# Attention scores of a pair of tiles in one run of eight tiles, values in one run, transposes without a zeros matmul ahead

**Profile.** One profiled execution on the slowest core, in us unless ns is written; L12 is line 12 of the kernel. 1 busy time (PEld: TensorE's weight loads), 2 busy tenths in 40 slices (PEclk: granted clock), 3 DMA queues, 4 the chain that ended last, 5 costly groups with the idle time before them and its releaser, 6 DMA issues.

```text
span 322.7 us, 5970 instructions; the slowest of 8 cores (318.7 to 322.7 us)
## 1 busy us (share of the span) xinstructions
PE 291.8 (90%) x2039; PEld 180.6 (56%) x2039; DVE 228.6 (71%) x644; ACT 167.6 (52%) x422; POOL 105.6 (33%) x150
## 2 busy tenths in 40 slices
PE   7598999999969989998988999999999999989691
PEld 2355545555647868876455666766766454434230
DVE  1478547777698766769679576487596449899966
ACT  2347645453257443331664575888768373738150
POOL 7252176435133000134214040222100074757560
PEclk9999999999989999999999999999998799999968
DMA  6995000000000000000000000000000000000000
GB/s 152 301 351 207 0 2 1 0 2 0 3 0 1 1 2 0 2 0 1 0 2 2 0 3 2 1 2 2 3 2 0 2 1 2 0 16 1 16 2 33
DMA packets 2290, 9.02 MB, mean 28 GB/s; under 512 B 260, under 2 KB 1284, under 8 KB 1836
## 3 DMA queue, kind: packets, MB, share of 16 engines
q1 hardware_dynamic: 1972, 7.98, 7.9%
q10 hardware_dynamic: 288, 0.66, 0.7%
HBM read 8.12 MB, written 0.52 MB: 27 GB/s over the span
## 4 chain that ended last, share of the span: by engine, by line
PE 60%; DVE 26%; ACT 6%; issue 6%; DMA 2%; DVEq 0%; ACTq 0%
PE psum L62 9%; PE psum L921 7%; PE psum L1416 7%; PE psum L1252 4%; PE psum L1200 3%; PE psum L951 3%; PE psum L534 3%; PE psum L549 3%; PE psum L1181 2%; DVE at_nm L1314 2%; PE psum L533 2%; PE psum L222 2%; DVE le_prod L1472 2%; DMA pack_first<-in_first 2%; DVE r_pre L810 2%
## 5 line engine op out<-in xcount | busy, mean ns | idle before, releaser
L62 PE MATMUL psum<-idle_zeros 128*128 128x512 bf16 x195 | 58.4, 400 | 8.8 <-DVE se_rest L981 2.5
L1416 PE MATMUL psum<-pack_last,r_xT 128*128 128x512 f32 x80 | 43.1, 673 | 3.3 <-DVE le_prod L1472 2.9
L921 PE MATMUL psum<-r_xT,pack_late 128*128 128x256 f32 x128 | 33.4, 386 | 0.9 <-DVE se_hid L972 0.9
L62 PEld LDWEIGHTS psum<-idle_zeros 128*128 128x128 bf16 x195 | 17.8, 102 | 27.7 <-issue 7.7
L1416 PEld LDWEIGHTS psum<-pack_last,r_xT 128*128 128x128 f32 x80 | 15.7, 212 | 19.1 <-issue 13.7
L921 PEld LDWEIGHTS psum<-r_xT,pack_late 128*128 128x128 f32 x128 | 23.7, 193 | 4.2 <-DVE se_hid L972 1.3
L1138 ACT ACTIVATE at_prob<-at_prob 128x512 f32<-128x512 f32 x32 | 20.0, 626 | 8.9 <-DVE at_prob L1318 8.6
L1404 ACT ACTIVATE le_prod<-psum,r_rw 128x128 f32<-128x128 f32 x64 | 17.8, 368 | 13.0 <-DVE r_rw L802 9.5
L1439 POOL TENSOR_TENSOR le_acc<-le_prod 128x512 f32<-128x512 f32 x8 | 10.1, 1266 | 42.7 <-ACT le_prod L1404 27.1
L1143 ACT ACTIVATE at_pT<-psum 128x512 f32<-128x512 f32 x32 | 19.0, 592 | 8.6 <-PE psum L1181 8.4
L1472 DVE TENSOR_TENSOR le_prod<-psum,r_rw 128x512 f32<-128x512 f32 x24 | 16.2, 687 | 10.2 <-PE psum L1416 9.6
(11 more groups left out here) (226 smaller groups left out, 593.8 us busy)
## 6 DMA issues: line engine op xcount, KB each, us to landing
pack_late<-in_late SPq DMA_DIRECT2D x1, 2924.0 KB, 20.9
pack_last<-in_last SPq DMA_DIRECT2D x1, 1400.5 KB, 24.4
ctx_rows<-in_ctx_rows SPq DMA_DIRECT2D x1, 1024.0 KB, 11.0
x<-in_x SPq DMA_DIRECT2D x4, 128.0 KB, 6.2
ctx_tokens<-in_ctx SPq DMA_DIRECT2D x1, 512.0 KB, 21.7
out<-x SPq DMA_DIRECT2D x4, 128.0 KB, 1.7
pack_mid<-in_mid SPq DMA_DIRECT2D x1, 431.0 KB, 8.2
pack_early<-in_early ACTq DMA_DIRECT2D x1, 392.0 KB, 6.7
```

Source lines behind the costliest of these rows:

```text
L62: pe.matmul(bank.ap, self.zeros[:, :], self.zeros[:, :].unsqueeze(1).to_broadcast([P, 4, P]), start=True, stop=True)
L921: mm = pe.matmul(bank.ap[:, TOK * half:TOK * half + TOK], w1[:, half, unit, :], xT[:, TOK * k:TOK * k + TOK], start=True, stop=True)
L1416: pe.matmul(bank.ap, xT[:, P * n:P * n + P], we[:, c, :], start=True, stop=True).then_inc(e_ready, 1)
```

**Old kernel.**

| | before |
|---|---|
| median of 3 runs | 325.62 us (324.67 to 327.47) |
| the profiled execution's own time | 324.69 us |
| its span on the slowest core | 322.7 us |
| TensorE busy | 291.8 us (90%) |
| VectorE busy | 228.6 us (71%) |
| ScalarE busy | 167.6 us (52%) |
| scores, first to last start | 154.7 to 246.7 us |

**Computes.**

```python
q = (Q @ Wq + bq).reshape(B, S, NUM_HEADS, D_K).transpose(0, 2, 1, 3)
k = (K @ Wk + bk).reshape(B, S, NUM_HEADS, D_K).transpose(0, 2, 1, 3)
...
scores = jnp.einsum('bhqd,bhkd->bhqk', q, k) * scale
attn = jax.nn.softmax(scores, axis=-1)
out = jnp.einsum('bhqk,bhkd->bhqd', attn, v)
...
return out @ Wo + bo
```

**Patch.** The scores of both halves of a pair are issued in one run, in the tick of the first half, into all four banks; `s_ready` and `pv_done` count once a pair. Exponential and transposes come one tick earlier, in ScalarE's list the copy of the transposes now stands ahead of the exponential, the values of both halves are issued in one run, and the zeros matmul ahead of each set of transposes is gone.

```diff
-    MAX, EXP, TURN, VALUES = 1, 2, 3, 5
+    MAX, EXP, TURN, VALUES = 1, 1, 2, 5
...
+    def pairs(t, lag):
+
+        return [k for k, half in halves(t, lag) if half == 0]
...
+        for k, half in halves(t, TURN):
+            act.wait_ge(pT_ready, 2 * k + half + 1)
+            if k >= 2:
+                act.wait_ge(pv_done, k - 1)
+            act.activation(pT[:, k % 2, half, :], pT_b.ap, ACT.Copy).then_inc(pT_done, 1)
         for k, half in halves(t, EXP):
             g.tables.use(act, Tables.EXP_LN)
             act.wait_ge(sub_done, 2 * k + half + 1)
             p = prob[:, k % 2, GH * half:GH * half + GH, :]
             act.activation(p, p, ACT.Exp, scale=SCALE).then_inc(exp_done, 1)
-        for k, half in halves(t, TURN):
-            act.wait_ge(pT_ready, 2 * k + half + 1)
-            if k >= 2:
-                act.wait_ge(pv_done, 2 * (k - 2) + half + 1)
-            act.activation(pT[:, k % 2, half, :], pT_b.ap, ACT.Copy).then_inc(pT_done, 1)
...
         for k, half in halves(t, TURN):
-            g.idle.work(pe, pT_b, 1)
             pe.wait_ge(exp_done, 2 * k + half + 1)
...
-        for k, half in halves(t, 0):
+        for k in pairs(t, 0):
...
-            if k % PPG == 0 and half == 0:
+            if k % PPG == 0:
                 g.idle.work(pe, s_b[0], 3 if j < 3 else 0)
...
-            for gr in range(GH * half, GH * half + GH):
+            for gr in range(G):
                 s_b[gr].claim(pe)
...
-            for gr in range(GH * half, GH * half + GH):
+            for gr in range(G):
                 f = slice(M * HD * gr, M * HD * gr + M * HD)
                 for i in range(BPT):
...
             mm.then_inc(s_ready, 1)
-            for gr in range(GH * half, GH * half + GH):
-                s_b[gr].left = (sub_done, 2 * k + half + 1)
+            for gr in range(G):
+                s_b[gr].left = (sub_done, 2 * k + gr // GH + 1)
...
-        for k, half in halves(t, VALUES):
+        for k in pairs(t, VALUES):
             j = k // PPG
-            pe.wait_ge(pT_done, 2 * k + half + 1)
-            if k % PPG == 0 and half == 0:
+            pe.wait_ge(pT_done, 2 * k + 2)
+            if k % PPG == 0:
                 pe.wait_ge(vB_done, j + 1)
                 at_b.claim(pe)
-            for c in range(HB // 2):
-                n = HB // 2 * half + c
+            for n in range(HB):
+                half, c = n // (HB // 2), n % (HB // 2)
...
-            dve.wait_ge(s_ready, 2 * k + half + 1)
+            dve.wait_ge(s_ready, k + 1)
```

More of the change, by code:

```diff
@@ L1089, in pool @@
             if j >= 2:
-                pool.wait_ge(s_ready, 2 * PPG * (j - 1))
+                pool.wait_ge(s_ready, PPG * (j - 1))
             for m in range(M // 2, M):
@@ L1110, in values_by_member @@
         if j >= VBS:
-            act.wait_ge(pv_done, 2 * PPG * (j - VBS + 1))
+            act.wait_ge(pv_done, PPG * (j - VBS + 1))
         v = (f1 if causal(j) else f0).ap[:, 0:TOK]
@@ L1129, in act @@
             act.wait_ge(qk_ready, j + 1)
-            act.wait_ge(s_ready, 2 * PPG * (j - 1))
+            act.wait_ge(s_ready, PPG * (j - 1))
             for k in range(2):
@@ L1276, in rotate @@
         if part == 0 and j >= 2:
-            dve.wait_ge(s_ready, 2 * PPG * (j - 1))
+            dve.wait_ge(s_ready, PPG * (j - 1))
         if part == 1 and j >= 1:
@@ L1303, in dve @@
         for j in group(t, WEIGH):
-            dve.wait_ge(pv_done, 2 * PPG * (j + 1))
+            dve.wait_ge(pv_done, PPG * (j + 1))
             if j >= 1:
```

**After the run.** New time over old: 1.045, so slower.

The changed kernel took 341.31 us (median of 4 runs, 340.96 to 342.27) against 325.25 us for the kernel before (4 runs beside it). The ratio is 1.045, with a 95% interval of 1.040 to 1.051. Forecast were 319 us, in a range from 312 to 325.5.

A forecast was written before the change was run, and what follows sets the result against it. TensorE, the busiest engine, could give up almost 20 of the pairs' 92 us, but VectorE would let through at best 12 us; unshortened small steps cut this to 7 us, giving 319 us, range 312 to 325.5.

The forecast's parts named there:

- Removing 32 zeros matmuls gives up to 10.2 us: TensorE's chain of waits in attention: dropping the zeros matmuls, 0.32 us each, saves at most 10.2 us.
- A falling clock as the strongest way to be slower: Attention, some 60 us: new waits without zeros drop granted clock to 0.77, near 331 us; slower by over 1%, chance 0.13.
- Eight tiles overlap as four do: Score runs on TensorE: eight tiles in place of two runs of four save 16 x 0.59 = 9.4 us.
- The loop over the pairs at 5.0 instead of 5.75 us each: Attention's 16 pairs: VectorE's 4.1 us plus 0.9 us exposed makes about 5.0 us a pair, at best 12 us less.
- Small steps of the first groups are not shortened: First groups and turn to cross attention: they wait for small-step chains the change doesn't shorten, so 7 us is taken.

**Why the prediction was wrong.**

**What made it slower.** TensorE's granted clock fell. In the kernel before, each of the 32 halves of attention has one zeros matmul (it computes nothing) ahead of its four transposes; a pair is two such halves. In attention and the stretch behind it, 155 to 275 us on the slowest core, it was 0.80 in the changed kernel and 0.97 before. Over the whole span that core spent about 63 us at half clock (its mean was 0.907, so 2 x 0.093 x 339.4) instead of 20. The two levels are 2.4 and 1.2 GHz, and nearly all of TensorE's work takes longer at the lower: a run of eight score tiles took 1.16 us at 0.50 and 0.69 us at 1.00. Two parts of the change lead there, each by itself: taking out the 32 zeros matmuls and nothing else made the kernel 343.2 us, issuing scores and values for pairs and nothing else made it 336.8 us, against 326.0 us. These losses of 17 and 11 us don't add up in the changed kernel, which lost 16.

The saved work didn't show because waits took its place: from 155 to 275 us TensorE was idle for 22.9 us on the slowest core, instead of 6.2. So the waits explain why nothing was gained, and the clock why the kernel became slower: with the zeros back in and the two longest waits filled, a core whose clock stayed at 1.00 through attention needed 324.3 us, against 322.7 before. In the changed kernel as it is, TensorE also waits 10.2 us for the exponential, and no run holds the clock there, so what these waits cost apart from the clock stays open.

**Removing 32 zeros matmuls gives up to 10.2 us: the step that failed.** The chain of waits showed 0.32 us for each, and the prediction booked them as work to be saved. Taking them out alone cost 17 us instead. They kept TensorE occupied between the dependent steps of attention (9.15 us busy of the 10 from 165 to 175 us, 8.12 us without them), and the clock at 1.00. Without them it fell to 0.50 at about 174.5 us, around waits of 0.86 and 0.55 us that with them were 0.48 and 0.38 us, and a second time for about 40 us on the slowest core while TensorE was shown busy without a gap. In the changed kernel, putting the zeros back gave 4.7 us.

**A falling clock as the strongest way to be slower, with a chance of 0.13 and 331 us.** The mechanism was right and both size and chance were off: it was taken to hold for 60 us at 0.77, and it held for 120 us at 0.80. (0.23 x 60 is 13.8 us, which on top of 319 us gives 333 us rather than 331.) The profile before had the sign: from 240 to 255 us the clock was 0.77, and the last wait ahead of its fall was one of 0.75 us, for the router's hidden layer, that ended at 245.12 us. It was no rule: one of 0.84 us that ended at 163.73 us had left the clock at 1.00.

**Eight tiles overlap as four do.** This was right. A run of eight score tiles took 0.69 us where four took 0.66, and TensorE's busy time in scores fell from 21.1 to 11.0 us on a core whose clock was 1.00 through attention. The page "TensorEngine Tiling (Array Packing)" of the Trainium skill says in its section Key Properties that different tiles can load weights and multiply in parallel; the trace agrees.

**The loop over the pairs at 5.0 instead of 5.75 us each, so 7 us less after a deduction.** This failed too. On a core with the clock at 1.00 through attention, with the zeros back and the two long waits filled, the time from the first scores to the end was 170.6 us against 168.0 before. The estimate spread VectorE's other work evenly over the pairs. In VectorE's list it stands in a block between the two halves of a pair: 3.4 us from the end of the first half's subtraction at 159.4 to the start of the second half's maximum at 162.8 us. With halves in turn TensorE waited 0.84 us for a subtraction at this place; a run of eight tiles has to wait until the block and the second half's subtraction are done. TensorE stood idle for 3.27 us twice, and the clock halved behind each. With the zeros back in, filling these two waits with zeros matmuls, the scores starting no earlier, took the kernel from 336.6 to 331.2 us; moving the second half's maximum and subtraction ahead of the block gave 330.2 us.

**Small steps of the first groups are not shortened, so 7 us and not 12.** No run measures this deduction by itself. But the argument should have gone further: it is in just these groups that the pairs opened the long waits.

The page "TensorE: Matmul & The Clock Gate" of the Trainium skill describes, in its section "A second HAM failure mode: psum-queue depth-cycling", a kernel whose clock swings because TensorE idles briefly between groups of matmuls. The runs here agree: the clock fell behind a wait of 1.34 us (ended at 200.13 us, in the changed kernel with only its two long waits filled) as well as behind those of 3.27 us. By that rule the zeros are part of the schedule and not spare work.

Open is why waits of much the same length cost the clock on one core and not on another: with the long waits filled and the zeros back, core 2 ended a wait of 0.69 us at 206.71 us and kept 1.00, core 5 ended the same wait of 0.69 us at 211.16 us and was at 0.50 from 215 to 218 us.

**What to carry to other kernels.**

Before taking out matmuls that compute nothing, look at what TensorE waits for right behind them and at the granted clock there: here taking out 32 of them, 0.32 us each and 10 us in all, cost 17 us by the clock. Merging two runs that alternate between buffers makes the merged run wait for the last reader of all of them, so read the reader's instruction list between the two halves, not its average load. Where a merge opens a long wait, test it by filling the wait before blaming its length.

**What the runs showed that was not expected.**

A TensorE that is shown busy all the time may stay at half clock for long. With the zeros taken out of the kernel before, the slowest core had 0.50 in every stretch of 10 us from 195 to 235 us with 10.00 us busy in each. It ran mostly transposes, scores on tiles of 32 rows and values of 18 columns there. In the kernel before, where the clock fell at about 248 us and the experts' matmuls of 512 columns followed from 249.69 us, it was back at 1.00 from 255 us. What ended the low clock was not tested.

Time at half clock isn't the whole account either. With the zeros taken out of the kernel before, 57 us more at half clock went with a span 17.3 us longer (340.0 against 322.7 us). If half of these 57 us is lost work, less the 10.2 us of zeros, that gives 18 us by estimate, close to the measured. In the changed kernel 43 us more went with 16.7 us more; by the same estimate, less the zeros and the 9.4 us of overlapped scores, it would be 2 us. The rest goes with TensorE's idle time, 16.7 us more of it from 155 to 275 us.
